# Query sums, query splits and a norm rearranged in a four-block transformer kernel

**Profiler page.** One profiled execution on the slowest core, in us unless ns is written; L12 is line 12 of the kernel. 1 busy time (PEld: TensorE's weight loads), 2 busy tenths in 40 slices (PEclk: granted clock), 3 DMA queues, 4 the chain that ended last, 5 costly groups with the idle time before them and its releaser, 6 DMA issues. The chain is left out here.

```text
span 3182.4 us, 53416 instructions
## 1 busy us (share of the span) xinstructions
PE 3049.8 (96%) x18474; PEld 2704.4 (85%) x18474; DVE 2046.9 (64%) x3205; ACT 1727.0 (54%) x3218; POOL 871.5 (27%) x709
## 2 busy tenths in 40 slices
PE   8999998999999999999999999979979899998898
PEld 8888887899999999899998999978858897776786
DVE  4433333788888888788887888864464546554676
ACT  4433344667766666666666666642243334443473
POOL 0000121344444444444443444432200122221202
PEclk9999999999999999999999999999989989999999
DMA  7665696767777676677766777557631110111685
GB/s 251 217 215 197 206 289 201 151 159 163 163 159 163 159 159 161 155 158 158 162 159 156 158 161 161 129 143 240 203 133 77 34 36 29 41 41 40 213 290 163
DMA packets 376184, 497.59 MB, mean 156 GB/s; under 512 B 34348, under 2 KB 283484, under 8 KB 375928
## 3 DMA queue, kind: packets, MB, share of 16 engines
q1 hardware_dynamic: 373368, 485.93, 56.5%
q0 software_dynamic: 2560, 8.39, 0.8%
HBM read 226.09 MB, written 133.87 MB: 113 GB/s over the span
## 5 line engine op out<-in xcount | busy, mean ns | idle before, releaser
L725 POOL TENSOR_TENSOR a_t_lo<-a_turned,a_t_hi 128x512 fp32r<-128x512 f32 x512 | 649.7, 1290 | 938.5 <-ACT a_t_hi L854 938.5
L845 ACT ACTIVATE a_probs<-a_ps_s,a_neg_max 128x1024 f32<-128x1024 f32 (+1 forms) x512 | 529.5, 1034 | 474.4 <-DVE a_neg_max L897 468.7
L890 DVE TENSOR_REDUCE a_half_max<-a_ps_s 128x1 f32<-128x1024 f32 (+1 forms) x512 | 571.2, 1116 | 190.9 <-PE a_ps_s L742 186.8
L740 PE MATMUL a_ps_s<-a_k_buf,a_q_buf 128*128 128x512 f32 (+1 forms) x1024 | 419.6, 410 | 17.8 <-ACT a_probs L845 11.7
L741 PE MATMUL a_ps_s<-a_k_buf,a_q_buf 128*128 128x512 f32 (+1 forms) x1024 | 386.0, 377 | 0.0
L742 PE MATMUL a_ps_s<-a_k_buf,a_q_buf 128*128 128x512 f32 (+1 forms) x1024 | 385.1, 376 | 0.0
L926 DVE TENSOR_TENSOR a_x_lo<-a_ps_x,a_x_hi 128x512 fp32r<-128x512 f32 (+1 forms) x512 | 314.4, 614 | 107.1 <-ACT a_x_hi L863 107.1
L916 DVE STREAM_TRANSPOSE a_turned<-xn 128x512 f32<-128x512 f32 x512 | 357.7, 699 | 0.0
L472 DVE TENSOR_TENSOR p_out<-p_ps_j,p_out 128x512 fp32r<-128x512 f32 (+3 forms) x196 | 152.9, 780 | 303.8 <-ACT p_out L400 303.8
L400 ACT ACTIVATE p_out<-p_ps_j 128x512 fp32r<-128x512 f32 (+3 forms) x196 | 142.1, 725 | 312.0 <-PE p_ps_j L293 312.0
L740 PE MATMUL a_ps_o<-a_t_hi,a_v_buf 128*128 128x256 f32 x1024 | 298.9, 292 | 6.1 <-issue 3.6
(11 more groups left out here) (437 smaller groups left out, 6944.6 us busy)
## 6 DMA issues: line engine op xcount, KB each, us to landing
xn<-a_probs SPq DMA_DIRECT2D x1024, 128.0 KB, 3.4
a_q_all<-p_out SPq DMA_DIRECT2D x64, 512.0 KB
a_q_buf<-a_q_all SPq DMA_DIRECT2D x128, 256.0 KB, 3.1
a_k_buf<-a_k_all SPq DMA_DIRECT2D x64, 464.5 KB, 4.0
a_v_all<-p_out SPq DMA_DIRECT2D x56, 512.0 KB
a_k_all<-p_out SPq DMA_DIRECT2D x48, 384.0 KB
a_v_buf<-a_v_all SPq DMA_DIRECT2D x64, 256.0 KB
a_o_all<-a_o_part SPq DMA_DIRECT2D x128, 128.0 KB, 3.1
```

Source lines behind the costliest of these rows:

```text
L725: pool.tensor_tensor(t_lo[:, slot, :, :], turned[:, slot, :, :], t_hi[:, slot, :, :].bitcast(F32), ALU.subtract).then_inc(t_done, 1)
L740: pe.matmul(o, w_hi, m_hi, start=first, stop=False)
L845: act.activation(probs[j][u.a][:, lo:hi], s_flat[:, lo:hi], ACT.Exp, bias=neg_max[:, j:j + 1], scale=SCALE, accum_out=half_sum[:, bass.ds( ...
L890: dve.reduce_max(half_max[:, half:half + 1], s_flat[:, lo:hi], AX.X).then_inc(max_done, 1)
```

**Timings so far.**

- median of 3 runs: 3189.24 us (3187.05 to 3197.71)
- profiled execution, its own time: 3184.14 us
- span of the profiled execution: 3182.4 us
- TensorE (PE) busy: 3049.8 us, 96%
- VectorE (DVE) busy: 2046.9 us, 64%
- ScalarE (ACT) busy: 1727.0 us, 54%
- GpSimd (POOL) busy: 871.5 us, 27%
- granted TensorE clock, mean: 0.979

**Task.**

```python
def _layernorm(x, axis=-1, eps=1e-05):
    m = jnp.mean(x, axis=axis, keepdims=True)
    v = jnp.var(x, axis=axis, keepdims=True)
    return (x - m) / jnp.sqrt(v + eps)
...
    def _L0_ffn_ref(h, gate_w, gate_b, w1, b1, w2, b2):
        ...
        b, s, d = h.shape
        vision_len = int(s * 0.3)
        text_strength = jnp.mean(jnp.abs(h[:, vision_len:, :]), axis=(1, 2), keepdims=True)
        vision_strength = jnp.mean(jnp.abs(h[:, :vision_len, :]), axis=(1, 2), keepdims=True)
        ...
        gate_logits = router_input @ gate_w + gate_b
        gate_scores = jax.nn.softmax(gate_logits, axis=-1)
        top_val, top_idx = jax.lax.top_k(gate_scores, TOP_K)
        ...
        expert_out = _expert_outputs(h, w1, b1, w2, b2)
        ...
    def _L1_xattn_ref(text, features, Wq_w, Wq_b, Wk_w, Wk_b, fn_w, qn_w, kn_w):
        EPS = 1e-06
        def rmsnorm(x, w):
            xf = x.astype(jnp.float32)
            var = jnp.mean(xf * xf, axis=-1, keepdims=True)
            return (xf * jax.lax.rsqrt(var + EPS)).astype(x.dtype) * w
        features_n = rmsnorm(features, fn_w)
        Q = jnp.einsum('btd,fd->btf', text, Wq_w) + Wq_b
        K = jnp.einsum('bsd,fd->bsf', features_n, Wk_w) + Wk_b
        Q = rmsnorm(Q, qn_w)
        K = rmsnorm(K, kn_w)
        scale = 1.0 / jnp.sqrt(jnp.asarray(K.shape[-1], dtype=Q.dtype))
        scores = jnp.einsum('btf,bsf->bts', Q, K) * scale
        attn = jax.nn.softmax(scores, axis=-1)
        return jnp.einsum('bts,bsf->btf', attn, features_n)
    ...
    x = x + _L0_xattn_ref(_layernorm(x, axis=-1), ctx_4096, ...)
    x = x + _L0_ffn_ref(_layernorm(x, axis=-1), ...)
    x = x + _L1_xattn_ref(_layernorm(x, axis=-1), ctx_4096, ...)
    x = x + _L1_ffn_ref(_layernorm(x, axis=-1), ...)
```

**Patch.**

- The norm block ahead of the gated experts is gone. Its statistics and norms are made inside that stage: tiles 0, 2, 4 on VectorE, 1, 3, 5 on ScalarE, 6 and 7 on GpSimd, each with a semaphore of its own, and TensorE turns a tile once it is normed. ScalarE copies the turned tile before it takes the magnitudes.
- The query sums: ScalarE makes a third output of each projected block, the biased query times z_col. GpSimd adds the four blocks of it, and of the squares, to one each; TensorE then makes one product with ones for each sum and query tile where it made four (squares) and eight (queries, high and low). The projection's bank is released behind the third ScalarE read.
- The split of a batch's queries (q_hi, q_lo) moves from the start of its round to the end of the round before, and the low part from GpSimd to VectorE; the first batch's stands ahead of the loop.
- `spread_inverses(0)` stands behind the first two score products instead of ahead of them.
- The exponents of the second query tile are split in two halves, put between the last copies of the first tile's turned probabilities.
- The key weights with qk_w (w2_hi, w2_lo) are split ahead of the query weights instead of in the first round of the projections.

```diff
@@ -1104,7 +1036,8 @@
     STEPS = TC * FC
     PIECES = DC + FC
     FUNCTIONS = (ACT.Tanh, ACT.Gelu, ACT.Silu)
-    assert E == len(FUNCTIONS) and TPB == 2 and VISION <= P and PIECES == STEPS and D == BANK and F == BANK
+    DVE_TILES, ACT_TILES, POOL_TILES = (0, 2, 4), (1, 3, 5), (6, 7)
+    assert TILES == 8 and E == len(FUNCTIONS) and TPB == 2 and VISION <= P and PIECES == STEPS and D == BANK and F == BANK
 
     with ExitStack() as ctx:
...
@@ -1194,6 +1132,10 @@
             pool.affine_select(out=text[:, :], in_=text[:, :], compare_op=ALU.is_ge, fill=0.0,
                                base=-VISION, pattern=[[0, P]], channel_multiplier=1).then_inc(masks_done, 1)
 
+            pool.wait_ge(shift_done, 1)
+            for t in POOL_TILES:
+                pool.tensor_scalar(xn[:, t, :], x_res[:, t, :], mean_var[:, t, 0:1], inverse[:, t:t + 1],
+                                   ALU.subtract, ALU.mult).then_inc(normed[t], 1)
             pool.wait_ge(magnitude_done, TILES)
             pool.memset(zeros[:, :], 0.0).then_inc(zeros_set, 1)
             pool.wait_ge(key_loaded, 16 * (2 + len(key_columns)))
...
@@ -1211,6 +1153,7 @@
             for t in range(TILES):
                 if t >= 2:
                     pe.wait_ge(xt_done, t - 1)
+                pe.wait_ge(normed[t], 1)
                 for c in range(DC):
                     tr = pe.transpose(ps_t[:, t % 2, c * P:(c + 1) * P], xn[:, t, c * P:(c + 1) * P], ident[:, :])
                 tr.then_inc(xt_ps, 1)
...
 
+            def normalize(t):
+                act.activation(xn[:, t, :], x_res[:, t, :], ACT.Identity, scale=inverse[:, t:t + 1],
+                               bias=shift[:, t:t + 1]).then_inc(normed[t], 1)
+
+            act.wait_ge(var_done, 1)
+            act.activation(deviation[:, :], var_eps[:, :], ACT.Sqrt).then_inc(deviation_done, 1)
+            act.wait_ge(shift_done, 1)
+            normalize(ACT_TILES[0])
             for t in range(TILES):
+                act.wait_ge(xt_ps, t + 1)
+                act.activation(xt_hi[:, :, t * P:(t + 1) * P], ps_t[:, t % 2, :].rearrange("p (c n) -> p c n", c=DC),
+                               ACT.Copy).then_inc(xt_hi_done, 1)
+                if t < 2:
+                    normalize(ACT_TILES[1 + t])
                 if t:
                     act.wait_ge(magnitude_done, t)
                 act.activation(magnitudes[:, :], xn[:, t, :], ACT.Abs, accum_out=magnitude[:, t:t + 1]).then_inc(magnitude_done, 1)
-                act.wait_ge(xt_ps, t + 1)
-                act.activation(xt_hi[:, :, t * P:(t + 1) * P], ps_t[:, t % 2, :].rearrange("p (c n) -> p c n", c=DC),
-                               ACT.Copy).then_inc(xt_hi_done, 1)
             act.wait_ge(gate_loaded, 16)
             act.wait_ge(pads_set, 2)
             act.activation(gate_hi[:, :, :], gate_raw[:, :, :], ACT.Copy).then_inc(gate_hi_done, 1)
...
                 dve.tensor_tensor(lo, raw, hi.bitcast(F32), ALU.subtract).then_inc(w_done, 1)
 
             for t in range(TILES):
+                dve.bn_aggr(mean_var[:, t, :], stats[:, t, :]).then_inc(mean_done, 1)
+            dve.wait_ge(mean_done, TILES)
+            dve.tensor_scalar(var_eps[:, :], mean_var[:, :, 1], norm_eps, None, ALU.add).then_inc(var_done, 1)
+            dve.wait_ge(deviation_done, 1)
+            dve.reciprocal(inverse[:, :], deviation[:, :]).then_inc(inverse_done, 1)
+            dve.wait_ge(inverse_done, 1)
+            dve.scalar_tensor_tensor(shift[:, :], mean_var[:, :, 0], -1.0, inverse[:, :], ALU.mult, ALU.mult).then_inc(shift_done, 1)
+            for t in DVE_TILES:
+                dve.tensor_scalar(xn[:, t, :], x_res[:, t, :], mean_var[:, t, 0:1], inverse[:, t:t + 1],
+                                  ALU.subtract, ALU.mult).then_inc(normed[t], 1)
+            for t in range(TILES):
                 dve.wait_ge(xt_hi_done, t + 1)
                 dve.tensor_tensor(xt_lo[:, :, t * P:(t + 1) * P], ps_t[:, t % 2, :].rearrange("p (c n) -> p c n", c=DC),
...
@@ -1469,6 +1433,7 @@
         probs = [shared[:, j * WIDTH:(j + 1) * WIDTH] for j in range(QT)]
         biased = [probs[j][:, D:2 * D] for j in range(QT)]
         squared = [shared[:, a * DC * TOK:(a + 1) * DC * TOK].rearrange("p (c n) -> p c n", c=DC) for a in range(2)]
+        biased_q = [at.rearrange("p (c n) -> p c n", c=DC) for at in (shared[:, 2 * DC * TOK:3 * DC * TOK], key_inv[:, D:D + DC * TOK])]
         bk_wide = key_inv[:, 0:DC * P].rearrange("p (c n) -> p c n", c=DC)
         pick = key_w[0:FIRST, 0:2, :].rearrange("k f d -> k (f d)").rearrange("k (t n) -> k t n", n=P)
...
@@ -1558,6 +1523,12 @@
                                    ALU.subtract, ALU.mult).then_inc(normed[t], 1)
             pool.memset(k_hi[:, :, CTX:WIDTH].bitcast(F32), 0.0).then_inc(set_up, 1)
             pool.memset(k_lo[:, :, CTX:WIDTH].bitcast(F32), 0.0).then_inc(set_up, 1)
+            for i in range(B):
+                pool.wait_ge(q_read, DC * (i + 1))
+                for n, parts in enumerate((squared[i % 2], biased_q[i % 2])):
+                    pool.tensor_tensor(parts[:, 0:2, :], parts[:, 0:2, :], parts[:, 2:4, :], ALU.add).then_inc(q_added, 1)
+                    pool.wait_ge(q_added, 4 * i + 2 * n + 1)
+                    pool.tensor_tensor(parts[:, 0, :], parts[:, 0, :], parts[:, 1, :], ALU.add).then_inc(q_added, 1)
             pool.wait_ge(table_done, 3)
             with pool.Fori(0, B) as b:
                 for t in range(KT):
@@ -1569,10 +1540,6 @@
 
                         pool.tensor_tensor(q_now[:, :, :], q_table[:, :, bass.ds(QT * b, QT)],
                                            ones[:, 0:3 * QT].rearrange("p (i j) -> p i j", i=3), ALU.mult).then_inc(now_done, 1)
-                    if t == 2:
-                        pool.wait_ge(q_hi_done, b + 1)
-                        pool.tensor_tensor(q_lo[:, :, :].rearrange("p c n -> p (c n)"), queries[:, bass.ds(b, 1), :].rearrange("p a n -> p (a n)"),
-                                           q_hi[:, :, :].rearrange("p c n -> p (c n)").bitcast(F32), ALU.subtract).then_inc(q_done, 1)
 
         @block.tensor
         def _(pe):
...
 
             def query_sums(i):
-                pe.wait_ge(q_squared, DC * (i + 1))
+                pe.wait_ge(q_added, 4 * (i + 1))
                 if i == 0:
-                    pe.wait_ge(z_done, 1)
                     pe.wait_ge(u_done, 1)
                     pe.wait_ge(bk_done, 1)
                 for j in range(QT):
                     at = QT * i + j
-                    for f in range(DC):
-                        pe.matmul(ps_p[:, 0, at:at + 1], squared[i % 2][:, f, j * P:(j + 1) * P], ones[:, 0:1],
-                                  start=f == 0, stop=f == DC - 1)
-                    for f in range(DC):
-                        pe.matmul(ps_p[:, 1, at:at + 1], qt_hi[i % 2][:, f, j * P:(j + 1) * P].bitcast(F32), z_col[:, f:f + 1],
-                                  start=f == 0, stop=False)
-                        mm = pe.matmul(ps_p[:, 1, at:at + 1], qt_lo[i % 2][:, f, j * P:(j + 1) * P].bitcast(F32), z_col[:, f:f + 1],
-                                       start=False, stop=f == DC - 1)
+                    pe.matmul(ps_p[:, 0, at:at + 1], squared[i % 2][:, 0, j * P:(j + 1) * P], ones[:, 0:1], start=True, stop=True)
+                    mm = pe.matmul(ps_p[:, 1, at:at + 1], biased_q[i % 2][:, 0, j * P:(j + 1) * P], ones[:, 0:1], start=True, stop=True)
                 mm.then_inc(qs_ps, 1)
 
             def transpose_features(t, at):
...
@@ -1735,7 +1695,6 @@
                     key_products(t)
                     if t == FIRST + 1:
                         turn_norms(0)
-                spread_inverses(0)
 
                 def scores(j, ch):
                     c0, n = CHUNKS[ch]
...
@@ -1778,6 +1737,7 @@
                 pe.wait_ge(q_done, b + 1)
                 scores(0, 1)
                 scores(0, 0).then_inc(s_ps, 1)
+                spread_inverses(0)
                 scores(0, 2)
                 turn_norms(1)
                 scores(0, 3).then_inc(s_ps, 1)
...
@@ -1838,6 +1798,9 @@
             act.wait_ge(shift_done, 1)
             for t in ACT_TILES:
                 normalize(t)
+            act.wait_ge(qk_w_done, 1)
+            for f in range(DC):
+                act.activation(w2_hi[:, f, :], key_w[:, f, :], ACT.Copy, scale=qk_w[:, f:f + 1]).then_inc(w2_hi_done, 1)
             weights_hi(0)
             weights_hi(1)
             weights_hi(2)
...
+            act.wait_ge(z_done, 2)
             for i in range(B):
                 if i + 1 < B:
                     inputs_hi(i + 1)
-                if i == 0:
-                    for f in range(DC):
-                        act.activation(w2_hi[:, f, :], key_w[:, f, :], ACT.Copy, scale=qk_w[:, f:f + 1]).then_inc(w2_hi_done, 1)
                 for f in range(DC):
                     act.wait_ge(qp_ps, DC * i + f + 1)
                     if i >= 2:
@@ -1863,6 +1823,8 @@
```

(66 more changed lines are left out.)

**Estimate beforehand.** TensorE, nearly always busy in the gated experts' opening and the attention stage, was taken to set the time. 24 + 5 + 16 - 2 + 3 + 1.5 - 3 = 44 us saved gave 3144 us, between 3128 and 3160.

**Effect.** New time over old: 0.9827, so faster.

The changed kernel takes 3135.66 us (median of 4 runs, 3131.16 to 3140.14), the kernel before 3189.06 us: 53.4 us less, a ratio of 0.9827 with a 95% interval of 0.9804 to 0.9851. The profiled executions lie closer (spans of 3138.4 and 3182.4 us), mostly because the grouped attention, which the change leaves alone, happened to end 5.6 us later in the one of after.

The account below looks back on a forecast made before the run.

Parts of the forecast that it names:

- The sums' passes: Query sums of the projections: four groups of 48 one-column passes, about 28 us, shrink to 3.6 us, removing 24 us.
- The clock: Behind each query-sum group: some 1.5 us return if so short a group no longer lowers the clock; 5 us taken.
- The price of the third ScalarE read: Projections: a third ScalarE read of each projected bank delays its release by 0.4 us, minus 3 us.
- The strongest case for a slower kernel: Projections: later bank release opens gaps at 16 blocks, clock stays at half, GpSimd's additions hold VectorE up: 3205 us; slower 0.02.
- The loop: Attention loop, four rounds: shorter waits on exponents, key inverses and c_k_lo give 16 us; first queries' split ahead, minus 2.
- The spread of the key inverses: Attention loop: of the 6.3 us of waits on the key inverses about 5 go behind score products.
- The queries' split: Attention loop: of 7.6 us on c_k_lo about 5 go, as GpSimd loses c_q_lo; first split ahead of loop, minus 2.
- the first split: Ahead of the attention loop: the split of the first queries now stands there and costs 2 us.
- the exponents: Attention loop: their 6.6 us wait goes, as the second tile's exponents start before the first tile's last copies.
- The norm: Gated experts' start, TensorE idle 12.4 us: tiles turned as normed, one barrier gone, three norms on ScalarE; 3 us gained.
- The key weights earlier: Scaled key weights: moving them earlier gives 1.5 us.

**Why the prediction was right, and where a step missed.**

The forecast was 3144 us, from 3128 to 3160; 3135.66 us was measured. The direction, the two main terms and their order were right. The terms of the loop and of the clock were too small, and those of the passes and of the norm too large; that the sum missed by 8 us alone is in part luck, as these misses cancel.

**The main cause.** TensorE is the engine that sets the end in the attention stage, and the change takes work and idle time out of its list there. The query sums are the largest part: with the sums alone as before the kernel took 3166.0 us, 30.3 us more than changed; some 14 of them are TensorE's clock, which blocks of one-column products lowered, and the rest the passes themselves. The three changes in the attention loop are the other: with them undone it took 3158.13 us, 22.5 us more. The two make 52.8 of the 53.4 us.

**The sums' passes (24 us forecast).** The forecast took four blocks of 48 one-column passes, 28 us, down to 3.6 us. The new blocks measured 0.9 us each, as forecast. But those 28 us already held some of the low clock. With the same 48 passes for each batch dealt singly among the triple products with the key weights, the kernel took 3153.23 us: against the block, the passes themselves are worth 15.4 us net of the new waits (about 18 without them), not 24, and the clock nearly all of the rest.

**The clock (5 us forecast).** The granted clock had a mean of 0.85 over the 87 us of projections before, though TensorE's records left it idle for under 3 us there, and 1.00 after. Dealing the same passes out, with nothing taken away, gave 12.8 us by time and 14.3 us by trace. In the kernel with the blocks the clock's mean was 0.83 over 85 us, which is a loss of 14 us too; that a pass among wide products took 0.10 us in place of 0.11 accounts for under 2 us. So the clock was worth some 13 to 14 us, in part inside the blocks (counted with the passes in the forecast) and in part behind them, where 7.5 us came back by the remainder (29.7 measured, plus 2.3 of new waits, less 24.5 of shortened blocks) and 5 had been forecast. The forecast had the mechanism, but for a gain in the clock it needed the blocks to be short enough, and it was not sure of that: in the changed kernel a block of 0.9 us did not lower it. The Trainium skill, page "TensorE: Matmul & The Clock Gate", Part 1, says "the default state is throttled, and activity releases the throttle". This case's traces agree in so far as a queue that was full, but of one-column products, ran at 0.67 to 0.81 of the clock and left it near 0.5 for some 3 us, and one mixed with wide products ran at 1.00.

**The price of the third ScalarE read (3 us forecast).** Right in size: TensorE waited 2.6 us on the low part of the projected queries, in place of 0.3 us in the changed kernel with the old sums. The third read takes 0.57 us of ScalarE's list; VectorE's product behind it took 0.47 to 0.49 us all 16 times, as before, so that GpSimd's additions did not slow it either. One of the four waits, the 1.18 us, came behind a reciprocal, a copy and two splits of VectorE that stand there as well. The strongest case for a slower kernel, a clock at half speed through the projections because of these gaps, did not come: gaps of 0.47 us, and one of 1.18 us, left the clock at 1.00.

**The loop (16 less 2 us forecast, 22 measured).** All three waits went as named: 20.5 us of waits became 2.5 us, 18.0 in place of the 16.6 that the forecast took. What it lacked is what such a wait costs beside its own length, and two terms were under-sized. The spread of the key inverses was put at 5 us, its idle time alone. With the first spread alone put back ahead of the scores, the loop took 8.8 us more, 5.5 of them waits. In its second round the clock fell within the spread (3.27 us in place of 2.05) and was low for 4.1 us behind it, in place of 3.2 us; the excess over the waits stood in the first two rounds, and the last two together cost 1.3 us, less than their waits. The queries' split was put at 5 less 2 us; put back alone it cost 8.1 us of the stage, of which the wait on c_k_lo (the low part of a turned context tile) explains 5.7. The 2 us that the first split was to cost ahead of the loop can't be seen: to the first turn of the key norms kernels with the split there took 100.5 to 101.9 us and kernels without it 101.0 and 102.0. By difference some 5 us of the stage are left for the exponents, where 6.6 us of waiting went; this change was not run alone, and the parts need not add up.

**Why the split cost so much.** It stood on GpSimd beside a VectorE product of two SBUF tiles, which took 2.80 us in place of 0.69, and TensorE then waited 1.45 us. On VectorE at the end of the round the same split takes 1.22 us, among copies of ScalarE for which VectorE waits up to 3.3 us at a time. The Trainium skill, page "GPSIMD Engine Reference", section "Key points", states that the engine shares its SBUF interfaces with VectorE, with "contention with DVE instructions in a 2-port perf mode or with two SBUF inputs"; by that rule the trace agrees, as the product with two SBUF inputs was the one that grew, while a VectorE subtraction with one input in PSUM took 0.68 us beside GpSimd's subtractions.

**The norm (3 us forecast).** Missed: with the norm back in a block of its own the gated experts' stage took 166.8 us, in place of 167.1 with the change, and the kernel 3138.16 us in one run. That run had a higher clock over the turned tiles (0.82 in place of 0.50). Against the kernel before, at the same clock there, the first hidden products came 0.9 us sooner, and that is all that the moved norm can be said to give. The start did come 2.8 us earlier (TensorE idle for 9.7 in place of 12.4 us). But the eight tiles then pass ScalarE one by one, and for the first two it needs a copy of 0.60, a norm of 0.81 and a magnitude of 0.62 plus 0.19 us each: the tiles behind them are turned 1.8 us apart, where two took 2.5 us before, which uses up about 1 us. About another 1 us goes at the end, as the magnitude now stands behind the copy and TensorE waits 1.18 us for the last one before it goes on to the gate products. These begin 18.7 us behind the last addition, in place of 19.2 in the kernel before. The step that failed is the charge for ScalarE: the norm's work moved into the list of the engine that paces the row, and the forecast put too little on it.

**The key weights earlier (1.5 us forecast).** 1.4 us are left to the first turn between the kernel before and the changed kernel with the old sums, which is all that this and the rest ahead of the loop can be worth together. TensorE's waits on the low part of the projected queries fell by 1.6 us between these two, which fits, but traces of the same code differ by as much.

**What to carry to other kernels.**

One-column products in a block of some 7 us cost twice here: the passes, and the clock within them and of the wide products behind them. Where they must be made, let ScalarE and GpSimd fold the terms first if they have time, or deal the small products singly among wide ones: the same 192 passes cost 13 us less that way. A wait in front of narrow products can cost more than its length (1.4 us of idle time cost 2.2 us a round in the mean, but nothing extra in two of four rounds), and before a norm is moved into a stage, count what it adds to the list of the engine that paces that stage.

**What the hardware showed that was not expected.**

- One-column products lower TensorE's clock with no idle time at all: in blocks of 6.5 to 7.7 us its mean fell to 0.81 to 0.67. One or two of them behind each triple product of 256 columns left it at 1.00 in the stretches that held them.
- Gaps of 0.47 us and one of 1.18 us between wide products left the clock at 1.00 in the projections of the changed kernel; 16 narrow products of 8 rows in 2.05 us, with no gap ahead of them, were followed by 1.2 us of wide products at a mean of 0.88 and then 3.2 us at 0.51.
- A VectorE product of two SBUF tiles (128x512 fp32) took 0.69 us alone and 2.80 us beside a subtraction of GpSimd that itself took 2.40 us: it ended 0.55 us behind that one, so that the two hardly ran side by side.
